# First attention block: where the write of the shared keys' parts stands on the transfer queue

**Profiler page.** The page is one execution under the profiler, slowest core; times in us unless marked ns, Lnnn a source line. Parts: engine busy times, 40 slices in busy tenths (PEclk is TensorE's granted clock), DMA queues, the critical chain, the costliest instruction groups (busy, mean ns, idle before and its releaser), DMA issues. The chain is left out here.

```text
span 1943.6 us, 27924 instructions
## 1 busy us (share of the span) xinstructions
PE 1536.8 (79%) x10272; PEld 1057.2 (54%) x10272; DVE 1060.5 (55%) x2610; ACT 637.7 (33%) x1208; POOL 572.9 (29%) x636
## 2 busy tenths in 40 slices
PE   5768767748999767878699588877996899768994
PEld 4556546745655434444588255546574566464552
DVE  6766647775445474655436656646525666561223
ACT  4433344301111123334233045541420455412331
POOL 7777777200000121211010244400002333004652
PEclk9876788659999878989799689996997899958997
DMA  6444436220000231311300554402015554081224
GB/s 186 121 131 136 128 105 182 78 71 0 1 1 1 36 53 29 51 29 28 114 1 1 115 101 101 99 3 64 28 39 118 101 107 100 18 287 59 80 79 168
DMA packets 145305, 152.99 MB, mean 79 GB/s; under 512 B 18539, under 2 KB 126100, under 8 KB 142100
## 3 DMA queue, kind: packets, MB, share of 16 engines
q1 hardware_dynamic: 128276, 105.05, 23.0%
q0 software_dynamic: 16896, 46.16, 8.0%
HBM read 123.87 MB, written 26.54 MB: 77 GB/s over the span
## 5 line engine op out<-in xcount | busy, mean ns | idle before, releaser
L871 DVE TENSOR_REDUCE a_row_max<-banks 128x2 f32<-128x512 f32 x384 | 241.2, 684 | 112.4 <-PE banks L636 107.2
L1726 POOL DMA_INDIRECT m_rows<-in_L_xattn_rpe,m_idx x258 | 267.8, 1038 | 80.2 <-issue 77.4
L636 PE MATMUL banks<-a_k_stack,a_q_stack 96*128 96x256 bf16 x768 | 152.7, 308 | 67.8 <-DMA a_k_stack<-a_k_parts_dram 44.2
L791 ACT ACTIVATE a_probs<-banks 128x512 f32<-128x512 f32 x256 | 143.7, 600 | 125.2 <-PE banks L662 122.3
L545 POOL MEMSET a_v<- 128x1536 f32 (+1 forms) x3 | 2.9, 980 | 580.5 <-POOLq L67 580.5
L1817 PE MATMUL banks<-all_ident,m_rows 128*128 128x128 f32 x516 | 89.8, 330 | 71.7 <-DMA m_rows<-in_L_xattn_rpe,m_idx 70.5
L636 PEld LDWEIGHTS banks<-a_k_stack,a_q_stack 96*128 96x128 bf16 x768 | 63.5, 104 | 148.5 <-DVE a_row_max L871 61.8
L1817 PEld LDWEIGHTS banks<-all_ident,m_rows 128*128 128x128 f32 x516 | 74.0, 174 | 81.5 <-DMA m_rows<-in_L_xattn_rpe,m_idx 78.4
L1955 ACT ACTIVATE m_rowsT<-banks 128x1024 f32<-128x1024 f32 (+2 forms) x66 | 66.4, 1006 | 145.5 <-PE banks L1817 145.5
L155 PE MATMUL banks<-f_w,f_hT 128*128 128x512 f32 x256 | 112.5, 598 | 0.0
L682 PE MATMUL banks<-a_probs,a_v 128*32 128x256 f32 x1536 | 107.2, 398 | 2.1 <-ACT a_probs L791 1.4
(11 more groups left out here) (406 smaller groups left out, 3213.9 us busy)
## 6 DMA issues: line engine op xcount, KB each, us to landing
m_decay<-m_neg_running_max SPq DMA_DIRECT2D x24, 512.0 KB, 5.9
a_k_stack<-a_k_parts_dram SPq DMA_DIRECT2D x96, 128.0 KB, 4.5
a_q_parts_dram<-a_q_parts SPq DMA_DIRECT2D x24, 384.0 KB, 2.7
a_q_stack<-a_q_parts_dram SPq DMA_DIRECT2D x64, 128.0 KB, 5.1
f_w_w<-in_L_ffn_w SPq DMA_DIRECT2D x32, 256.0 KB, 5.4
a_q_stack<-a_q_parts_dram SPq DMA_DIRECT2D x16, 384.0 KB, 4.7
a_k_parts_dram<-a_k_parts SPq DMA_DIRECT2D x16, 384.0 KB, 2.8
m_rows<-in_L_xattn_rpe,m_idx POOLq DMA_INDIRECT x258
```

Of the source, the lines that this page charges most:

```text
L636: mm = pe.matmul(ps[:, j * S:(j + 1) * S], Q[b % BUFS][0:ROWS, h + j, t * P:(t + 1) * P], K[b % BUFS][0:ROWS, 0 if shared_kv else h + j, : ...
L791: act.activation(probs[:, h % 8, :, :].rearrange("p m s -> p (m s)"), PS[:, n % RING0, :], ACT.Exp).then_inc(exp_done, 1)
L871: dve.tensor_reduce(MX[:, t, h:h + 2], bank(b, ("A", i)).rearrange("p (h m) -> p h m", h=2), AX.X, ALU.max).then_inc(emptied(b, ("A", i)), 1)
L1726: pool.indirect_dma_start(out=rows[:, i % RING, j, :], out_offset=None, in_=io["L0_xattn_rpe"], in_offset=bass.IndirectOffsetOnAxis(ap=idx ...
```

**Starting point.**

| what | value |
|---|---|
| time, median of 3 runs | 1943.62 us (1941.53 to 1946.41) |
| profiled execution: its own time, its span | 1945.29 us, 1943.6 us |
| granted TensorE clock, mean | 0.852 |
| PE busy | 1536.8 us (79%) |
| DVE busy | 1060.5 us (55%) |
| ACT busy | 637.7 us (33%) |
| POOL busy | 572.9 us (29%) |

**Computes.**

```python
qp = jnp.einsum('bld,ed->ble', q, Wq)                 # b 8, l 256, d 256
scores = jnp.einsum('bld,bmd->blm', qp, kv)
idx = jnp.argmax(scores, axis=-1)
mem = jnp.take_along_axis(kv, idx[..., None], axis=1)
mkv = jnp.einsum('bld,ed->ble', mem, Wkv)
mk, mv = jnp.split(mkv, 2, axis=-1)                   # 16 wide, one for all heads
qh = qp.reshape(b, l, 16, 16).transpose(0, 2, 1, 3)
attn = jax.nn.softmax(jnp.einsum('bhld,bmd->bhlm', qh, mk) / 4, axis=-1)
out = jnp.einsum('bhlm,bmd->bhld', attn, mv)
return jnp.einsum('bld,ed->ble', out.transpose(0, 2, 1, 3).reshape(b, l, d), Wc)
```

**Patch.** The write of the keys' parts to DRAM becomes a function of its own. In the first attention block (`shared_kv`) it is issued, with its wait for the split, ahead of the rows of maxima; the six reads stay behind them. In the other two attention blocks, and for the first two batches, the order of the transfers stays as it was.

```diff
+            def store_k(b):
+                sync.wait_ge(k_split, b + 1)
+                sync.dma_start(k_dram[b % BUFS].rearrange("s (k p) l -> p s k l", p=KP), k_parts[:, :, :, :]).then_inc(k_out, 16)
+
             def stack_k(b):
                 buf = b % BUFS
-                sync.wait_ge(k_split, b + 1)
-                sync.dma_start(k_dram[buf].rearrange("s (k p) l -> p s k l", p=KP), k_parts[:, :, :, :]).then_inc(k_out, 16)
                 sync.wait_ge(k_out, 16 * b + 16)
...
             for b in (0, 1):
                 stack_q(b)
+                store_k(b)
                 stack_k(b)
             stack_max(0)
             for b in range(B - 1):
                 if b + 2 < B:
                     if not shared_kv:
+                        store_k(b + 2)
                         stack_k(b + 2)
                     stack_q(b + 2)
+                    if shared_kv:
+                        store_k(b + 2)
                 stack_max(b + 1)
                 if b + 2 < B and shared_kv:
                     stack_k(b + 2)
```

**Outcome.** The kernel now needs 0.53% less time.

| | before | after |
|---|---|---|
| median of 6 runs each | 1941.26 us (1939.12 to 1946.41) | 1931.43 us (1928.03 to 1933.98) |
| profiled execution: its own time, its span | 1945.29 us, 1943.6 us | 1929.45 us, 1927.7 us |
| granted TensorE clock, mean of the span | 0.852 | 0.851 |
| PE busy | 1536.8 us | 1537.7 us |

The ratio is 0.9947, with a 95% interval of 0.9930 to 0.9963: the change takes 9.8 us off.

The account below looks back on a forecast made before the run. The prediction took TensorE's waits for stacked keys at the pass heads to bound the first attention block. Six passes x 1.78 = 10.7 us, less about a tenth for the clock, left 9.6 us and 1934.0 us, between 1929.0 and 1940.0.

Parts of the forecast that it names:

- The heads are what bounds the block: First attention block: no engine is full; TensorE idles at pass heads for stacked keys, 31.2 us in seven waits.
- The write costs the maxima nothing: SyncE in the first attention block: write issued at 791.55, through by 792.13, ahead of the maxima's start at 792.45.
- The reads begin 1.78 us earlier, six times, 10.7 us: Heads of six passes in the first attention block: reads follow the maxima without a wait, 10.7 us off the path.
- 2.2 was forecast: Head of the pass shown: TensorE still waits for the keys, about 2.2 us in place of 3.92.
- A tenth taken back for the clock: First attention block: denser matmuls may be granted less clock, so the gain falls from 10.7 to 9.6 us.
- the forecast's way to a slower kernel, a fall to 0.83: Six passes: clock falls from about 0.925, losing 16.4 us, kernel 1949 us; slower by over 0.3% had chance 0.03.
- The forecast's gain of 9.6 us: Whole kernel: 10.7 us from six passes, less about a tenth for the clock, giving 1934 us.

**Why the prediction was right in its mechanism, and where a term was off.**

The main cause: at the head of each pass over a batch TensorE waits for the stacked keys of the next batch, and the change starts their reads from DRAM 1.7 us earlier, since the write that they depend on is issued and lands while SyncE has other transfers to issue. (A head is the first matmul that reads those keys; the block has six that the change can reach.) In two traces of either kernel TensorE's waits for the keys at the six heads fell from 25.0 and 24.0 us to 13.8 and 14.6, by 10.3 us of mean. Measured were 1941.26 us before and 1931.43 after, 9.8 us less; in a second comparison, 1942.64 and 1926.92, 15.7 less.

**The heads are what bounds the block: confirmed.** The forecast took TensorE's idle time at the heads for time of the kernel. With the gap put back by a second write of the same 24 KB that SyncE waits for, the early write left in place, the kernel took 1943.08 us, and the kernel before 1942.64. With the second write issued but not waited for it took 1935.01. TensorE's waits for the keys at the heads were 24.6 us and 18.5 us in these two.

**The write costs the maxima nothing: confirmed.** The forecast was that the write would be through before the row maxima are ready to be transferred. In the pass shown the maxima were issued 0.93 us after the keys' split ended, in both kernels. SyncE idled in that time before.

**The reads begin 1.78 us earlier, six times, 10.7 us: right, and a little large.** In that pass it was 1.71 us (4.51 us from the split's end to the reads, then 2.80), and of it TensorE's wait gave 1.57 (3.92 to 2.35 us, where 2.2 was forecast), as the six reads themselves took SyncE 2.83 us to issue and not 2.63. Over all heads it gave 10.3 us, a little of it by accident: in each trace of the kernel before, SyncE took 0.8 to 1.4 us longer over the reads of one head, which then waited 5.14 and 4.60 us. Without these two the mean wait fell from 3.92 to 2.37 us, which makes 9.3 us for six. The wait for landing and the issue both counted, 1.1 and 0.7 us of SyncE's time a head, by the kernel with a second write that was not waited for. The page "DMA: Bandwidth & Descriptors" of the Trainium skill, in its section on the anatomy of one DMA, says that a wait on a semaphore is spent by the sequencer that issues, ahead of the dispatch, and not by the DMA engines. The traces agree: SyncE stood from 794.85, the end of the write's issue, to 796.03 us before the change.

**A tenth taken back for the clock: wrong in its sign.** The prediction took 1.1 us off the gain, since denser matmuls might be granted less clock. The two stretches that it gave for this, the same 178 matmuls in 26.37 us at 0.90 and in 24.93 at 0.95, show what a lower clock costs; no run shows that denser work brings one. The traces showed the opposite in the block: five whole passes were granted 0.92 and 0.93 of mean in the two traces of the kernel before, and 0.95 in both of the changed kernel. With the gap put back, by a second write that SyncE waits for between the maxima and the reads, they were granted 0.92 again. So the forecast's way to a slower kernel, a fall to 0.83, did not come either.

The lower clock did not go away with the shorter waits; less of the work ran at it. Over the 7 us behind a head TensorE was granted 0.53 to 0.59 at seven of twelve heads before and 0.76 at five; in the changed kernel 0.76 at ten and 1.00 at two. One head shows the price: from its first matmul to the second of the final logits behind it, it took 6.33 us before the change, at 0.55, and 5.44 after it, at 0.76. For some 3.5 heads a trace this 0.9 us makes about 3 us, an estimate. Another head that began slow, with four matmuls in 1.04 us, was granted 0.76 over its 7 us; the pass behind it, less the wait that ends it, took 27.3 us, and the same pass of the changed kernel 27.4. So the start alone tells little. The block became 13.2 us shorter (284.6 us of mean, then 271.4), 2.9 more than the waits for keys account for, though the waits for maxima grew by some 0.4.

The Trainium skill's page "TensorE: Matmul & The Clock Gate", in the section on HAM oscillation, says that waits for a transfer can drop TensorE to half its clock, so that the next tile starts slow. The trace agrees where the four matmuls behind a wait of 3.92 us took 1.04 us. Behind one of 2.35 us they took 0.61, and the granted clock fell to 0.50 within the next 2 us, with TensorE busy.

**Why the total still came out near the forecast.** In part this is luck. The forecast's gain of 9.6 us met 9.8 in the first comparison, but the block gave 13.2 and the second comparison 15.7. The rest of the kernel, which no run here changed, took between 1651.7 and 1661.2 us in eight traces, a scatter as wide as the gain; it was 4.5 us shorter of mean in the two traces of the changed kernel than in the two of the kernel before, and whether the change has a part in that is not shown. The two comparisons' intervals for the ratio, 0.9930 to 0.9963 and 0.9882 to 0.9948, overlap at a gain of 10 to 13.6 us. So the forecast is at the low end, and the clock is the term that was mis-sized: taken as 1.1 us lost, where some 3 were gained.

**What stays open.** With the reads moved ahead of the maxima as well, the waits at the heads move to the maxima (22.4 us in place of 16.9 for both) and the block took 279.2 and 279.3 us in its two traces, 7.8 over the changed kernel. Its total time was 1930.69 us in one comparison and 1933.57 in another, the first of them 12.0 us under the kernel before, where that block explains 5.3. And what decides how much of the work behind a wait runs at the lower clock was not found: a wait of 2.91 us ended at it (after one of 1.59 us just before), and one of 3.89 did not.

**What to carry to other kernels.**

On a queue that one engine issues in order, a write and the read that depends on it should not stand side by side: put independent transfers between them, and the landing is hidden behind their issue. Before moving the write up, look whether the work it waits for ends sooner than that of the transfer it overtakes (here 0.9 us sooner); if not, the wait moves to the other. And when a head needs two things, moving one of them wholly ahead of the other passes the wait on to the other (here 22.4 us for the maxima alone, where both had cost 16.9).

**What the runs showed of the hardware that was not expected.**

- Shortening waits of TensorE from about 4 us to 2.4 raised the clock of what follows: passes of the same matmuls were granted 0.95 of mean in place of 0.92 and 0.93, and were busy 24.9 us of mean in place of 25.9 and 25.5.
- A head can begin at full clock and lose it a little later: behind a wait of 2.35 us the first 1.00 us ran at 1.00, and a stretch of 2.80 us that began 1 us after that at 0.50, with TensorE busy all through both. Only two of the changed kernel's twelve heads kept the full clock, after waits of 2.23 and 2.30 us.
- The issue of a 24 KB write took SyncE 0.58 us right behind the three rows of maxima, and 0.30 us where the queue had been quiet. With the reads right behind that quiet write they began 1.50 us after the start of its issue, and not 1.76.
- In some passes SyncE took longer to issue the same transfers: before the change the six reads of one pass took it 3.98 us and not 2.63, and the head behind them waited 5.14 us and not 3.9. Others fell on the three rows of maxima, in the changed kernel too (2.69 us and not 1.77, for one). No run here tells why.
